# Ternary weight quantising moved from GpSimd and VectorE to ScalarE and VectorE, inside an RWKV-6 attention kernel

## The edit

`neg` and GpSimd's comparison go. ScalarE computes w * (1/s) + BIG in f32, in place in the staging buffer, where BIG = 1.5 * 2^23 makes the addition round to whole numbers. VectorE clips that to BIG - 1 and BIG + 1, in place. ScalarE subtracts BIG and writes fp8. The store of `q8` and the refill of a staging buffer now wait for ScalarE's second pass. ScalarE runs the second pass two chunks behind the first (LAG), and VectorE clips one slot behind (DLAG). Staging buffers go from 4 to 5, also while the weights are summed. In `part_b` ScalarE gets up to four chunk calls at its end; VectorE's places change a little (none in the first quarter of `part_a`, one more after `mix("w")`).

```diff
-NSTG = 4
-NNEG = 2
+NSTG = 5
+DLAG = 1
...
-            def cut(i):
-                staged(8 + NCHUNK + i)
-                if i >= NNEG:
-                    gp.wait_ge(v_q8, i - NNEG + 1)
-                gp.tensor_scalar(neg[i % NNEG][:], stg[i % NSTG][:],
-                                 wsc[:, 3 + i // 32:4 + i // 32], None, ALU.is_lt
-                                 ).then_inc(g_neg, 1)
+            def refill(i):
+                if i + NSTG < NCHUNK:
+                    gp.wait_ge(s_q8, i + 1)
+                    stage(8 + NCHUNK + i + NSTG, chunk_src(i + NSTG))
 
             def put(i):
-                gp.wait_ge(v_q8, i + 1)
+                gp.wait_ge(s_q8, i + 1)
                 gp.dma_start(out=chunk_dst(i), in_=q8[i % 2][:]).then_inc(q_q8[i % 2], 16)
-                if i + NSTG < NCHUNK:
-                    stage(8 + NCHUNK + i + NSTG, chunk_src(i + NSTG))
...
+            def q_chunk(n):
+                if qn[1] >= qnt_count(n):
+                    return
+                i = qn[0]
+                j = 8 + NCHUNK + i
+                if i == 0:
+                    sc.wait_ge(v_thr, 1)
+                sc.wait_ge(q_stg[j % NSTG], 16 * (j // NSTG + 1))
+                sc.activation(stg[j % NSTG][:], stg[j % NSTG][:], AF.Identity, bias=big_c,
+                              scale=wsc[:, i // 32:i // 32 + 1]).then_inc(s_rw, 1)
+                if i >= LAG:
+                    q_put(i - LAG)
+                qn[0] += 1
+                qn[1] += 1
+
+            def q_put(i):
+                sc.wait_ge(v_rw, i + 1)
+                if i >= 2:
+                    sc.wait_ge(q_q8[i % 2], 16 * (i // 2))
+                sc.activation(q8[i % 2][:], stg[(8 + NCHUNK + i) % NSTG][:], AF.Identity,
+                              bias=nbig_c, saturate=False).then_inc(s_q8, 1)
...
             def part_a(n):
...
                     if c < 3:
                         sum_chunk(n)
+                    if c >= 1:
+                        q_chunk(n)
                 rs(n, 3)
...
                         ek(m, p)
                         sum_chunk(n)
+                        q_chunk(n)
                     for u in range(4):
                         v_evac(m, u)
+                        if u == 1:
+                            q_chunk(n)
                     if m + 2 < NT:
                         ln_rstd(m + 2)
                         ln_apply(m + 2)
+                    for i in range(4):
+                        q_chunk(n)
...
-                v.wait_ge(g_neg, i + 1)
-                if i >= 2:
-                    v.wait_ge(q_q8[i % 2], 16 * (i // 2))
-                v.scalar_tensor_tensor(q8[i % 2][:], stg[i % NSTG][:], wsc[:, i // 32:i // 32 + 1],
-                                       neg[i % NNEG][:], ALU.is_gt, ALU.subtract, saturate=False
-                                       ).then_inc(v_q8, 1)
+                v.wait_ge(s_rw, i + 1)
+                w = stg[(8 + NCHUNK + i) % NSTG][:]
+                v.tensor_scalar(w, w, BIG - 1.0, BIG + 1.0, ALU.max, ALU.min).then_inc(v_rw, 1)
```

More of the change, by code:

```diff
@@ L23 @@
 RND = 1536.0
+BIG = 12582912.0
 C4 = float(np.exp(1e-4))
@@ L61, in build @@
         lnw, lnb, eps_c, c4_c = [cf[:, 298 + i:299 + i] for i in range(4)]
-        one_c = cf[:, 0:1]
+        one_c, big_c, nbig_c = cf[:, 0:1], cf[:, 302:303], cf[:, 303:304]
         ident, bones = cb[:, 0:128], cb[:, 128:256]
@@ L78, in build @@
             stg = [A("stg%d" % i, [128, 1024], F32) for i in range(NSTG)]
-            neg = [A("neg%d" % i, [128, 1024], BF16) for i in range(NNEG)]
             q8 = [A("q8_%d" % i, [128, 1024], F8) for i in range(2)]
@@ L153, in build @@
         v_wv, v_abs, v_acc, v_thr, v_q8 = [S("v_" + k) for k in ("wv", "abs", "acc", "thr", "q8")]
-        v_vb, g_neg = S("v_vb"), S("g_neg")
+        v_vb, v_rw, s_rw, s_q8 = [S(k) for k in ("v_vb", "v_rw", "s_rw", "s_q8")]
         p_w, p_r, p_args, p_k, p_b, p_v, p_o, p_sc, p_kv, p_far, p_av, p_var, p_wsum = [
@@ L299, in stage @@
                 gp.dma_start(out=stg[j % NSTG][:], in_=src).then_inc(q_stg[j % NSTG], 16)
-            def staged(j):
-                gp.wait_ge(q_stg[j % NSTG], 16 * (j // NSTG + 1))
             def sum_free(i):
@@ L342, in _ @@
                         stage(8 + NCHUNK + i, chunk_src(i))
-                    gp.wait_ge(v_thr, 1)
                 a = sum(QNT_TILES[:max(n - Q0, 0)])
                 for i in range(a, a + qnt_count(n)):
-                    cut(i)
                     if i >= LAG:
                         put(i - LAG)
+                        refill(i - LAG)
                 if n + 1 == Q0 + len(QNT_TILES):
@@ L351, in _ @@
                         put(i)
+                        refill(i)
         @blk.scalar
         def _(sc):
-            sums = [0]
+            sums, qn = [0], [0, 0]
             def sum_chunk(n):
@@ L360, in sum_chunk @@
                 if i in sum_range(n):
-                    sc.wait_ge(q_stg[i % NSTG], 16 * ((8 + i) // NSTG + 1))
-                    sc.activation(stg[i % NSTG][:], stg[i % NSTG][:], AF.Abs,
+                    sc.wait_ge(q_stg[(8 + i) % NSTG], 16 * ((8 + i) // NSTG + 1))
+                    sc.activation(stg[(8 + i) % NSTG][:], stg[(8 + i) % NSTG][:], AF.Abs,
                                   accum_out=acc[:, i:i + 1]).then_inc(s_abs, 1)
                     sums[0] += 2
+            def q_chunk(n):
[18 more added lines that the diff above has]
+                              bias=nbig_c, saturate=False).then_inc(s_q8, 1)
             def ln_rstd(m):
@@ L483, in part_b @@
                         ln_apply(m + 2)
+                    for i in range(4):
+                        q_chunk(n)
+                if n + 1 == Q0 + len(QNT_TILES):
+                    for i in range(NCHUNK - LAG, NCHUNK):
+                        q_put(i)
+                qn[1] = 0
             for i in range(2):
@@ L540, in sum_chunk @@
                 if i in sum_range(n):
-                    v.wait_ge(q_stg[i % NSTG], 16 * ((8 + i) // NSTG + 1))
-                    v.tensor_reduce(acc[:, i:i + 1], stg[i % NSTG][:], axis=AX.X, op=ALU.add,
+                    v.wait_ge(q_stg[(8 + i) % NSTG], 16 * ((8 + i) // NSTG + 1))
+                    v.tensor_reduce(acc[:, i:i + 1], stg[(8 + i) % NSTG][:], axis=AX.X, op=ALU.add,
                                     apply_absolute_value=True).then_inc(v_abs, 1)
@@ L551, in q_chunk @@
                     qn[1] += 1
-                    if n == Q0 and qn[1] <= LAG:
+                    if n == Q0 and qn[1] <= DLAG:
                         return
                 i = qn[0]
-                v.wait_ge(g_neg, i + 1)
-                if i >= 2:
-                    v.wait_ge(q_q8[i % 2], 16 * (i // 2))
-                v.scalar_tensor_tensor(q8[i % 2][:], stg[i % NSTG][:], wsc[:, i // 32:i // 32 + 1],
-                                       neg[i % NNEG][:], ALU.is_gt, ALU.subtract, saturate=False
-                                       ).then_inc(v_q8, 1)
+                v.wait_ge(s_rw, i + 1)
+                w = stg[(8 + NCHUNK + i) % NSTG][:]
+                v.tensor_scalar(w, w, BIG - 1.0, BIG + 1.0, ALU.max, ALU.min).then_inc(v_rw, 1)
                 qn[0] += 1
@@ L583, in w_scales @@
                 v.drain()
-                v.tensor_scalar(wsc[:, 0:3], wsc[:, 9:12], 0.5, None, ALU.mult)
-                v.tensor_scalar(wsc[:, 3:6], wsc[:, 9:12], -0.5, None, ALU.mult)
+                v.reciprocal(wsc[:, 0:3], wsc[:, 9:12])
                 v.tensor_scalar(wsc[:, 6:9], wsc[:, 9:12], 1.0 / 127.0, None, ALU.mult)
@@ L753, in part_a @@
                         w_scales()
-                    q_chunk(n)
+                    if c >= 1:
+                        q_chunk(n)
                 if m + 1 < NT:
@@ L792, in part_b @@
                 if n + 1 == Q0 + len(QNT_TILES):
-                    for i in range(LAG):
+                    for i in range(DLAG):
                         q_chunk(n, True)
@@ L1217, in _prep_inputs @@
     cf[:, 299] = np.tile(f("L0_attn_ln_b"), 2)
-    cf[:, 300], cf[:, 301] = EPS, C4
+    cf[:, 300], cf[:, 301], cf[:, 302], cf[:, 303] = EPS, C4, BIG, -BIG
     cb = np.zeros((128, 322), np.float32)
```

## The computation

```python
def _weight_quant(w):
    scale = 1.0 / jnp.clip(jnp.mean(jnp.abs(w)), 1e-05)
    wq = jnp.clip(jnp.round(w * scale), -1.0, 1.0) / scale
    return w + jax.lax.stop_gradient(wq - w)

gate = jax.nn.silu(_bitlinear(x, w_gate))     # 4096 x 1024
up = _bitlinear(x, w_up)                      # 4096 x 1024
return _bitlinear(gate * up, w_down)          # 1024 x 4096
```

## The kernel as it stood

| | |
|---|---|
| time, median of 3 runs | 2758.98 us (2614.12 to 2782.36) |
| profiled execution: time | 2607.55 us |
| profiled execution: span of the slowest core | 2606.0 us |
| busy: TensorE, VectorE, ScalarE, GpSimd | 2235.1, 1578.8, 856.8, 449.2 us |
| first and last GpSimd comparison (start) | 588.1, 1174.2 us |
| one GpSimd comparison, one VectorE comparison (median) | 2846, 1277 ns |

### One profiled run, no edit

One profiled execution on the slowest core, in us unless ns is written; L12 is line 12 of the kernel. 1 busy time (PEld: TensorE's weight loads), 2 busy tenths in 40 slices (PEclk: granted clock), 3 DMA queues, 4 the chain that ended last, 5 costly groups with the idle time before them and its releaser, 6 DMA issues.

```text
span 2606.0 us, 43064 instructions; the slowest of 8 cores (2582.0 to 2606.0 us)
## 1 busy us (share of the span) xinstructions
PE 2235.1 (86%) x15746; PEld 1174.5 (45%) x15746; DVE 1578.8 (61%) x2645; ACT 856.8 (33%) x1438; POOL 449.2 (17%) x400
## 2 busy tenths in 40 slices
PE   2588888888777767783699999999999999999998
PEld 1355555555544444452344444444444444444443
DVE  4577777777888878864354554545455454545542
ACT  2255555554444333341122121222212122221210
POOL 1011111105666667661000000000000000000000
PEclk9788999999989888995899999999999999999998
DMA  9866555554556665444412223121212312121231
GB/s 179 155 179 179 178 179 178 171 167 98 162 163 171 164 171 164 151 134 170 121 41 69 45 65 69 45 69 41 69 45 66 67 48 69 41 69 43 67 65 33
DMA packets 300766, 284.05 MB, mean 109 GB/s; under 512 B 240912, under 2 KB 245264, under 8 KB 300560
## 3 DMA queue, kind: packets, MB, share of 16 engines
q1 hardware_dynamic: 262992, 155.46, 23.7%
q0 software_dynamic: 37568, 125.85, 17.5%
HBM read 184.79 MB, written 46.14 MB: 89 GB/s over the span
## 4 chain that ended last, share of the span: by engine, by line
PE 69%; DVE 8%; DMA 7%; issue 6%; ACT 3%; POOL 2%; DVEq 2%; SPq 1%; ACTq 1%; POOLq 0%
PE ps L1173 32%; PE ps L1184 17%; PE ps L925 5%; PE ps L943 4%; PE ps L1030 2%; DVE mix L627 2%; PE ps L1012 2%; POOL neg L316 2%; PE ps L1092 1%; DVE vb L673 1%; DVE q L558 1%; PE ps L1095 1%; PE ps L1064 1%; DMA hqT<-hqb 1%; PE ps L1085 1%
## 5 line engine op out<-in xcount | busy, mean ns | idle before, releaser
L1173 PE MATMUL ps<-wg_s,hqT 128*128 128x512 fp8e4 x2048 | 485.5, 380 | 48.5 <-DMA hqT<-hqb 47.4
L1173 PE MATMUL ps<-wu_s,hqT 128*128 128x512 fp8e4 x2048 | 485.0, 380 | 0.0
L515 ACT ACTIVATE sil<-ps,dqg 128x512 f32<-128x512 f32 x256 | 174.8, 687 | 895.0 <-PE ps L1173 894.3
L1184 PE MATMUL ps<-wd_s,gqT 128*128 128x512 fp8e4 x2048 | 453.5, 383 | 7.1 <-DMA gqT<-gqb 7.1
L854 DVE SCALAR_TENSOR_TENSOR gu<-ps,dqu,sil 128x512 f32<-128x512 f32 x256 | 192.0, 750 | 315.1 <-PE ps L1173 238.7
L1173 PEld LDWEIGHTS ps<-wg_s,hqT 128*128 128x128 bf16 x2048 | 200.2, 98 | 292.6 <-issue 53.3
L316 POOL TENSOR_SCALAR neg<-stg,wsc 128x1024 bf16<-128x1024 f32 x96 | 286.5, 2984 | 230.1 <-DVE q L558 185.8
L1184 PEld LDWEIGHTS ps<-wd_s,gqT 128*128 128x128 bf16 x2048 | 201.7, 99 | 253.8 <-issue 23.7
L1173 PEld LDWEIGHTS ps<-wu_s,hqT 128*128 128x128 bf16 x2048 | 200.8, 98 | 242.8 <-issue 2.1
L627 DVE SCALAR_TENSOR_TENSOR mix<-dx,cf_s,xT 128x256 bf16<-128x256 bf16 x512 | 238.2, 518 | 2.5 <-issue 0.2
L881 DVE SCALAR_TENSOR_TENSOR x<-ps,dqd,x 128x1024 f32<-128x1024 f32 x32 | 41.1, 1284 | 252.8 <-PE ps L1184 252.8
(11 more groups left out here) (109 smaller groups left out, 2757.8 us busy)
## 6 DMA issues: line engine op xcount, KB each, us to landing
stg<-wgt POOLq DMA_DIRECT2D x64, 512.0 KB, 5.7
stg<-wut POOLq DMA_DIRECT2D x64, 512.0 KB, 5.4
stg<-wdt POOLq DMA_DIRECT2D x64, 512.0 KB, 4.6
xin<-x SPq DMA_DIRECT2D x32, 512.0 KB, 6.3
xres<-x SPq DMA_DIRECT2D x32, 512.0 KB, 6.1
x<-xres SPq DMA_DIRECT2D x32, 512.0 KB, 3.3
x<-x SPq DMA_DIRECT2D x32, 512.0 KB, 4.1
out<-x SPq DMA_DIRECT2D x32, 512.0 KB, 3.2
```

The costliest lines, as they stand in the source:

```text
L515: sc.activation(sil[fc % 2][:], bank(fc % 2), AF.Silu, scale=dqg[:, g % 2:g % 2 + 1]).then_inc(s_sil, 1)
L1173: i = t.matmul(bank(b), hqT[g % 2][:, kc, :], w[:, kc, fc * 512:(fc + 1) * 512], start=(kc == 0), stop=(kc == 7))
L1184: i = t.matmul(bank(4 + hf), gqT[:, kc, :], wd[:, kc, hf * 512:(hf + 1) * 512], start=(kc == 0), stop=(kc == 31))
```

## Forecast, written ahead of the run

VectorE was taken to pace the eight quantising tiles; 8 x 5.5 = 44 us there plus about 10 us from the fifth buffer, off about 2612 us, gave 2558 us, with 2522 to 2608 us to hold 8 times in 10.

## On the chip

The kernel now needs 1.0% less time.

The changed kernel takes 2585.01 us (median of 4 runs, 2580.32 to 2592.77). Its ratio to the kernel before is 0.9897, with a 95% interval of 0.9862 to 0.9932. Some runs, of the kernel before (its four in this comparison go from 2612.51 to 2782.36 us) and of the experiments, were disturbed, with some cores at a lower clock, and ratios and comparisons leave them out. The gain is about 27 us, half of the 54 us that the prediction added up.

A forecast was written before the change was run, and what follows sets the result against it.

The forecast's parts named there:

- the 54 us that the prediction added up: Whole kernel: 44 us from the eight quantising tiles and about 10 us from the fifth staging buffer in the summing tiles.
- the work of the engines: Per quantising tile: VectorE's busy time falls from 59.3 to 50 us, ScalarE's rises from 31.23 to 59 us.
- The slowdown of VectorE by GpSimd's arithmetic: In quantising tiles, GpSimd's arithmetic stretches VectorE instructions such as `re` (967 against 681 ns); removing it saves 3 us.
- ScalarE's price: Per quantising tile: ScalarE's added passes, with exponentials queued behind them, take back 2 to 3 us of VectorE's 8 us gain.
- a tile is VectorE's work plus a fixed idle time: In summing and quantising tiles, VectorE's idle time hardly differs (18 and 16 us), so its work sets tile length.
- The prediction's own way to the other side: Quantising tiles: ScalarE becomes pacemaker, adding some 4 us to 75; kernel about 2640 us; slower by over 2%, chance 0.08.
- the fifth buffer: In the summing tiles, a fifth staging buffer saves about 10 us more.
- the range: Kernel time of 2522 to 2608 us, meant to hold 8 times in 10.

## Review

### Why the prediction was half right

**The main cause.** The kernel got only 1.0% faster, 27 us, because tiles 8 to 12, the bulk of the quantising, did not get shorter (73.7 us before, 74.0 after): what VectorE gained there, ScalarE took back. With both ScalarE passes of the quantising cut to 64 of 1024 columns, and VectorE's work unchanged at 48.4 us, the tile took 67.3 us. So without most of ScalarE's work the change was worth 6.4 us per tile (73.7 - 67.3), and that work cost 6.7 (74.0 - 67.3).

**Right: the work of the engines.** VectorE was to fall from 59.3 to 50 us per quantising tile and fell to 48.8; ScalarE was to rise to 59 and rose to 56.6. The slowdown of VectorE by GpSimd's arithmetic was real. The product `re`, whose two operands lie in SBUF (the working memory), took 967 ns on average in such a tile and takes 680 without GpSimd's comparisons, while `kt`, which has one operand in PSUM (where TensorE leaves its products), took 682 then and 687 now. On the profiled core of the kernel before, the 23 `re` products that overlapped a comparison averaged 1195 ns and the 41 others 681 (none over 684). The Trainium skill, in "SBUF — State Buffer", section "SBUF: two separate sides", says that a VectorE instruction with two SBUF inputs can be blocked by a GpSimd instruction that reads SBUF; the trace agrees on which of these two is held up. It does not show `re` held to the comparison's end: in the kernel before, one began 0.09 us into a comparison and ended at 1.67 us of its 2.85.

```profile
1148.85 2.85 POOL L316 TENSOR_SCALAR neg<-stg,wsc 128x1024 bf16<-128x1024 f32 x1
```

```profile
1148.94 1.58 DVE L651 TENSOR_TENSOR re<-rr,ek 128x512 bf16<-128x512 f32 x1
```

**Wrong: the size of ScalarE's price.** This is the step that failed. The sum took 8 us per tile as the gain on VectorE and gave 2 to 3 us back for ScalarE's passes queued between the exponentials, which left 5.5 us for each of eight tiles. Measured in tiles 8 to 12, the gain is 6.4 us and the price 6.7, which leaves nothing. Under it lay the reading that a tile is VectorE's work plus a fixed idle time. VectorE's idle time was 16 to 18 us in the two tiles read before, and rose to 25 after; taking another 5.8 us off VectorE by clipping only 64 columns gained 1.8 us per tile.

Busy for 56.6 of 74 us looks like room for ScalarE, but in the stretch of the decays and k products it has almost none: it is busy there for 19.4 of 20.0 us (11.7 of 17.2 before; medians over the cores and tiles 8 to 12). Two passes, 2.4 us, follow every pair of decays, and the next decays and `ek` (the exponentials of k), which VectorE and TensorE wait for, stand behind them. That stretch took 17.2 us before, 20.0 after and 15.5 with narrow passes; TensorE's granted clock in it went with it, 1.00, 0.91 and 1.00, so a part of the loss goes with the clock. ScalarE's idle time lies elsewhere in the tile, where the program's order keeps these passes from using it; no run moved them there. The prediction's own way to the other side, that ScalarE becomes the pacemaker and stretches each tile by 4 us over the old length, named this mechanism, but the tile ended 0.3 us over its old length.

**Missed: a wait made by the place of one call.** VectorE's clip between the output products waits for a ScalarE pass that stands behind the layer norm, which itself waits for VectorE: 2.4 us per tile. With one chunk call moved ahead of the layer norm, into ScalarE's idle time, the tile went from 74.0 to 72.1 us and the kernel to 2566.57 us, a ratio of 0.9838 to the kernel before.

**Too small: the fifth buffer.** The prediction gave it 10 us. In the summing tiles it is worth 18: put into the kernel before, for those tiles alone, it took the seven of them from 470.7 to 452.2 us and the kernel to 0.993 of its time. That is two thirds of the measured gain and has nothing to do with where weights are quantised. The changed kernel also can't do without it: with four buffers it took 1.0141 of the time before, its quantising tiles 80.0 us.

**Not forecast: the end.** Tile 13, with no layer norm left to feed, fell from 73.9 to 68.8 us; tiles 14 and 15 together fell from 102.1 to 96.0. Before, two comparisons of 1.28 us, with waits of 1.5 and 1.9 us for stores, stood between tile 14's last VectorE work and tile 15; now one clip with a wait of 0.4 does. That reading comes from the traces alone; no run isolated it, and with nothing but the fifth buffer in the summing tiles the same two tiles took 99.1 us, so half of it may have another cause.

The time lay inside the range, but for other reasons than given, and there luck had a part: 44 us were expected from the quantising tiles and about 11 came (tiles 7 to 15, from 619.2 to 608.5 us), all of them from the first and the last ones; 10 were expected from the buffer and 18 came.

### What to carry to other kernels

When work moves to an engine that runs in order, its busy share over a tile says little: here 56.6 of 74 us hid a stretch with 19.4 of 20.0. Ask in which stretch it has idle time, and what stands behind each new instruction there. When a change also alters a buffer count, price that part by itself, both as a gain where it wasn't meant and as a need of the new scheme, which may hold a buffer longer. A wait between two engines can sometimes be had back by moving one call into the idle time ahead of it, as here 1.9 us per tile.

### What the runs showed of the hardware that I had not expected

A ScalarE pass with scale and bias both read from memory took 1240 ns on 128x1024, the one with a bias alone 1147 ns (they write f32 and fp8). The Trainium skill, in "ScalarE: Activation LUTs", section "What ACT_TABLE_LOAD costs", gives about 93 ns for each such operand; the difference here is 93 ns.

VectorE's clip of 128x1024 f32 in place, two operations in one instruction, took 693 ns, against 1278 ns for the comparison with two tensor inputs and an fp8 output that it replaced.
